# New step orders in the attention and the recurrent block, and the loops of three blocks written out

### What does this kernel compute?

```python
# layer 0: grouped-query attention, 32 query heads, 8 key heads of 16
scores = jnp.einsum('bkgld,bksd->bkgls', q, k) * scale + mask
out = jnp.einsum('bkgls,bksd->bkgld', jax.nn.softmax(scores, axis=-1), v) @ Wo + bo
x = layer_norm(out + hidden_state) * gamma + beta
# layer 1: non-local block, softmax over 512 x 512 for each sample
f = jnp.einsum('bci,bcj->bij', phi, theta)
y = jnp.einsum('bij,bjo->bio', jax.nn.softmax(f, axis=-1), g_x)
w_y = jnp.einsum('oc,btc->bot', Wz, y) + bz
x = gamma * (w_y - mean) * rsqrt(var + EPS) + beta + x   # mean, var over all samples
# layer 2: recurrence with a decay w, then a feed-forward part
xm = xa[:, :, None] + sx[:, :, None] * (maa_stack + xxx)  # gives r, k, v, w, g
def step(s, rkvw):
    a = k_t[..., :, None] * v_t[..., None, :]
    out = jnp.einsum('bhi,bhij->bhj', r_t, u * a + s)
    return (a + w_t[..., :, None] * s, out)
x1 = x + group_norm(out) * g @ Wo.T
x = x1 + sigmoid(xr2 @ Wfr.T) * (square(relu(xk2 @ Wfk.T)) @ Wfv.T)
# layer 3: attention with 16 heads over 128 keys, then GELU MLP of width 2048
hidden = attention(layer_norm(x), context) @ cproj_w + cproj_b + x
x = hidden + gelu(layer_norm(hidden) @ fc_w + fc_b) @ proj_w + proj_b
```

### What does the change do?

The slots of phase A become a new order: the slot borders mean nothing there, only the order and the offsets. Steps `ta3`, `tb3` and `fs1` move to an earlier turn's list (offsets 0, 0 and -1), `wy0` to a later one (-2). Phase B gets a new order: among others `stats` of the first norm moves from slot 1 to slot 2, `g0x` ahead of `whiten` and `n1` in slot 3, `shift` from slot 3 to behind `gn_div` in slot 4, `sum3` and `k1x` to other slots, and the second norm's `stats` from slot 9 to 10. Phase C keeps its order. In all three phases every engine's loop is replaced by a Python loop, so that all turns are written out with constant waits. Two waits are added in phase A: TensorE waits for the late weights ahead of `q0`, and VectorE for the previous product before it takes the next reciprocal.

```diff
--- before.py
+++ after.py
@@ -151,11 +151,10 @@
 
 
     SLOTS = [
-        [("sc0", 0), ("ta3", -1), ("cT", 1), ("tb3", -1), ("k", 1), ("fs1", -2), ("pv3", -1), ("th0", -1), ("xT", 1), ("fTa1", -2), ("fTb1", -2),
-         ("xb1", -1)],
-        [("sc1", 0), ("o1", -1), ("ta0", 0), ("y1", -2), ("tb0", 0), ("f0", -1), ("v", 1), ("n1", -1), ("pv0", 0), ("fr0", -1), ("wy1", -2)],
-        [("sc2", 0), ("ta1", 0), ("tb1", 0), ("q0", 1), ("fs0", -1), ("pv1", 0), ("th1", -1), ("fTa0", -1), ("fTb0", -1), ("xb0", 0)],
-        [("sc3", 0), ("o0", 0), ("ta2", 0), ("y0", -1), ("tb2", 0), ("f1", -1), ("q1", 1), ("n0", 0), ("pv2", 0), ("fr1", -1), ("wy0", -1)],
+        [("sc0", 0), ("fTa1", -2), ("fTb1", -2), ("cT", 1), ("pv3", -1), ("th0", -1), ("sc1", 0), ("k", 1), ("xT", 1)],
+        [("ta0", 0)],
+        [("tb0", 0), ("f0", -1), ("o1", -1), ("q0", 1), ("y1", -2), ("n1", -1), ("fr0", -1), ("sc2", 0), ("wy0", -2), ("ta1", 0), ("tb1", 0), ("fs0", -1), ("pv0", 0), ("pv1", 0), ("v", 1), ("th1", -1), ("fTa0", -1), ("sc3", 0), ("ta2", 0), ("fTb0", -1), ("wy1", -2), ("xb0", 0), ("tb2", 0), ("xb1", 0), ("f1", -1), ("fr1", -1), ("y0", -1), ("fs1", -1), ("pv2", 0), ("o0", 0), ("ta3", 0), ("n0", 0), ("tb3", 0)],
+        [("q1", 1)],
     ]
     OFF = {s: off for slot in SLOTS for s, off in slot}
     ITEMS = {}
@@ -260,12 +259,7 @@
                         else:
                             skip(i + 1, s)
 
-            for i in (-1, 0, 1):
-                turn(Turn(None, add=i), i % 2, True)
-            with eng.Fori(0, (N - 4) // 2) as reg:
-                for u in range(2):
-                    turn(Turn(reg, 2, 2 + u), u, False)
-            for i in range(N - 2, N + 2):
+            for i in range(-1, N + 2):
                 turn(Turn(None, add=i), i % 2, True)
 
         def skipped(eng, who):
@@ -391,12 +385,7 @@
                 for dst, name in [(wthT[:, part], "L1_WthetaT"), (wphT[:, part], "L1_WphiT"), (wzT[part, :], "L1_WzT"), (ci[part, :], "L1_ci")]:
                     sp.dma_start(dst, dram[name]).then_inc(*loaded_rest.up(16))
             sp.dma_start(vec[:, :], dram["vecs"][:, 0:KC]).then_inc(*loaded_rest.up(16))
-            for i in (-1, 0, 1):
-                turn(Turn(None, add=i), i % 2, True)
-            with sp.Fori(0, (N - 4) // 2) as reg:
-                for u in range(2):
-                    turn(Turn(reg, 2, 2 + u), u, False)
-            for i in range(N - 2, N + 2):
+            for i in range(-1, N + 2):
                 turn(Turn(None, add=i), i % 2, True)
             sp.wait_ge(kept_loaded.sem, kept_loaded.seen)
             for g in range(G):
@@ -489,6 +478,8 @@
                             mm = nc.tensor.matmul(bank[:, g * P:g * P + P], cT[:, c, g * T:g * T + T], wv[:, c, :], start=(c == 0), stop=(c == KC - 1))
                     mm.then_inc(*ring.filled.up())
                 elif s[0] == "q":
+                    if g == 0:
+                        pe.wait_ge(loaded_rest.sem, loaded_rest.seen)
                     bank = fill(j, s, moved=[("xT", 1)])
                     for m in range(2):
                         at = (2 * g + m) * P
@@ -665,6 +656,8 @@
                     if (j + -1).exists():
                         dve.wait_ge(*full(j + -1, "o%d" % g))
                     bank = take(dve, j, s)
+                    if n or (j + -1).exists():
+                        dve.wait_ge(*(out(j, "pv%d" % (n - 1)) if n else out(j + -1, "pv%d" % (NR - 1))))
                     nc.vector.reciprocal(rec[:, :], bank[:, 2 * T:4 * T]).then_inc(*den_inverted.up())
                     dve.wait_ge(*den_inverted(j, n + 1))
                     nc.vector.tensor_tensor(attT[g][:, 2 * (n % 2):2 * (n % 2) + 2, :], bank[:, 0:2 * T].rearrange("p (c t) -> p c t", c=2),
@@ -756,22 +749,22 @@
 
     LAG = {"p": 1, "l": 0, "f": -1, "e": -2}
     SLOTS_OF = [
-        [("e", "fv0"), ("p", "x2"), ("l", "v0x")],
-        [("e", "fv1"), ("p", "stats")],
-        [("l", "u"), ("l", "v0y"), ("l", "ut")],
-        [("p", "whiten"), ("f", "gn_mean"), ("p", "n1"), ("l", "v1"), ("l", "g0x"), ("f", "gn_var"), ("p", "shift")],
-        [("f", "gn_div"), ("l", "g0y"), ("l", "g1x"), ("l", "g1y"), ("f", "gate")],
-        [("p", "h"), ("l", "own0"), ("p", "a0")],
+        [("p", "x2"), ("e", "fv0"), ("l", "v0x")],
+        [("e", "fv1")],
+        [("l", "u"), ("l", "v0y"), ("p", "stats"), ("l", "ut")],
+        [("l", "g0x"), ("p", "whiten"), ("p", "n1"), ("f", "gn_mean"), ("f", "gn_var"), ("l", "v1")],
+        [("f", "gn_div"), ("p", "shift"), ("l", "g0y"), ("l", "g1x"), ("l", "g1y"), ("f", "gate")],
+        [("p", "h"), ("p", "a0"), ("l", "own0")],
         [],
         [("p", "a1")],
-        [("f", "o0"), ("f", "o1")],
-        [("p", "td"), ("p", "sum3"), ("p", "k0x"), ("f", "stats")],
-        [("p", "sum2"), ("p", "w"), ("p", "k0y"), ("p", "k1x")],
-        [("f", "whiten"), ("p", "k1y"), ("f", "n2")],
-        [("p", "m4"), ("p", "r0"), ("l", "own1")],
-        [("f", "shift"), ("p", "r1"), ("p", "first")],
+        [("f", "o0"), ("f", "o1"), ("p", "sum3")],
+        [("p", "td"), ("p", "k0x")],
+        [("p", "w"), ("f", "stats"), ("p", "k0y")],
+        [("f", "whiten"), ("l", "own1"), ("p", "k1x"), ("p", "k1y"), ("f", "n2"), ("p", "sum2")],
+        [("p", "m4"), ("p", "r0"), ("f", "shift")],
+        [("p", "r1"), ("p", "first")],
         [("p", "uk"), ("f", "fk0")],
-        [("f", "fk1"), ("f", "fr0"), ("f", "fr1")],
+        [("f", "fr0"), ("f", "fk1"), ("f", "fr1")],
     ]
 
     def fills(kind, step):
@@ -1166,10 +1154,8 @@
 
             for n in EARLY:
                 mixed(n)
-            with sp.Fori(0, (N - 4) // 2) as reg:
-                for u in range(2):
-                    turn(Turn(reg, 2, 2 + u), u, False)
-            turn(Turn(None, add=N - 2), 0, True)
+            for n in range(2, N - 1):
+                turn(Turn(None, add=n), n % 2, True)
             before = Turn(None, add=N - 1)
             wait(x2_saved.all(before))
             wait(xn_ready[0].all(before))
@@ -1947,10 +1933,8 @@
                     else:
                         skip(i + 1, s)
 
-            turn(Turn(None, add=-1), True)
-            with eng.Fori(0, NG - 1) as reg:
-                turn(Turn(reg), False)
-            turn(Turn(None, add=NG - 1), True)
+            for i in range(-1, NG):
+                turn(Turn(None, add=i), True)
 
         def skipped(eng, who):
 
@@ -2022,10 +2006,7 @@
             weight(loaded_att, W["cproj_w"], "cproj_w")
             weight(loaded_mlp, fc_w, "fc_w")
             weight(loaded_mlp, proj_w, "proj_w")
-            turn(Turn(None, add=-1), True)
-            with sp.Fori(0, NG - 2) as reg:
-                turn(Turn(reg), False)
-            for i in range(NG - 2, NG):
+            for i in range(-1, NG):
                 turn(Turn(None, add=i), True)
             for g in range(G):
                 sp.wait_ge(*stored[g](NG - 1, 16))
```

### What does the profiler show before the change?

The page is one execution under the profiler, slowest core; times in us unless marked ns, Lnnn a source line. Parts: engine busy times, 40 slices in busy tenths (PEclk is TensorE's granted clock), DMA queues, the critical chain, the costliest instruction groups (busy, mean ns, idle before and its releaser), DMA issues. The chain is left out here.

```text
span 4187.9 us, 78498 instructions
## 1 busy us (share of the span) xinstructions
PE 3971.5 (95%) x30176; PEld 2492.2 (60%) x30176; DVE 2254.8 (54%) x2705; ACT 1503.1 (36%) x2622; POOL 1405.5 (34%) x1178
## 2 busy tenths in 40 slices
PE   6999999997999999999999999978999999999998
PEld 5666666664666666666666667644544544545443
DVE  3666666664267777766777774325433434434430
ACT  2555555554234434444344433212222322312220
POOL 2333333342254555554554553103121211211210
PEclk8999999998999999999999999988999999999999
DMA  3221222211411001000110002132011010110100
GB/s 102 77 82 65 70 79 79 67 65 66 138 70 51 31 31 41 31 31 31 34 45 33 31 31 83 71 109 109 1 42 37 5 41 3 39 42 1 42 10 10
DMA packets 123637, 212.18 MB, mean 51 GB/s; under 512 B 19296, under 2 KB 39776, under 8 KB 121760
## 3 DMA queue, kind: packets, MB, share of 16 engines
q1 hardware_dynamic: 120736, 200.80, 13.9%
q10 hardware_dynamic: 2560, 6.29, 0.4%
HBM read 125.24 MB, written 67.11 MB: 46 GB/s over the span
## 5 line engine op out<-in xcount | busy, mean ns | idle before, releaser
L2118 PE MATMUL c_pR<-c_proj_w,c_fcT 128*128 128x512 f32 x1024 | 460.0, 597 | 7.2 <-PEq L1965 3.2
L2058 PE MATMUL c_pR<-s_Wfr,c_fc_w 128*128 128x512 f32 x1024 | 458.8, 598 | 5.7 <-ACTq L1965 1.9
L1661 DVE COPY_PREDICATED b_A<-b_mask,b_pS 128x2048 f32<-128x2048 uint32 x96 | 304.4, 3171 | 184.7 <-PE b_pS L1316 183.7
L718 POOL TENSOR_TENSOR a_S<-a_S,a_negmax 128x2048 f32<-128x2048 f32 x64 | 230.9, 3608 | 489.9 <-DVE a_negmax L652 489.9
L1814 POOL TENSOR_TENSOR b_R<-b_R,b_Wh 128x512 f32<-128x512 f32 x192 | 220.1, 1146 | 503.8 <-PE b_pS L1316 503.8
L2058 PEld LDWEIGHTS c_pR<-s_Wfr,c_fc_w 128*128 128x128 f32 x1024 | 191.9, 191 | 246.1 <-issue 241.4
L2118 PEld LDWEIGHTS c_pR<-c_proj_w,c_fcT 128*128 128x128 f32 x1024 | 189.2, 190 | 235.3 <-issue 224.1
L2128 ACT ACTIVATE c_fcT<-c_pR,s_vec 128x512 f32<-128x512 f32 x128 | 88.0, 688 | 609.7 <-PE c_pR L2058 580.9
L2229 DVE TENSOR_TENSOR c_res<-c_res,c_pR 128x512 f32<-128x512 f32 x128 | 88.0, 688 | 399.8 <-PE c_pR L2118 374.9
L2255 POOL TENSOR_TENSOR c_S<-c_S,c_negmax 128x1024 f32<-128x1024 f32 x64 | 121.3, 1895 | 524.3 <-DVE c_negmax L2201 524.3
L1316 PE MATMUL b_pS<-b_R,b_kT 32*128 32x128 f32 x6144 | 228.2, 285 | 42.1 <-POOL b_kT L1819 27.6
(11 more groups left out here) (262 smaller groups left out, 7843.7 us busy)
## 6 DMA issues: line engine op xcount, KB each, us to landing
a_c<-ctx SPq DMA_DIRECT2D x16, 512.0 KB, 4.0
a_x<-x SPq DMA_DIRECT2D x16, 512.0 KB, 5.0
a_kexp<-a_kT SPq DMA_DIRECT2D x512, 16.0 KB, 1.8
mid_cT<-a_cT SPq DMA_DIRECT2D x16, 512.0 KB, 2.6
a_xl<-x SPq DMA_DIRECT2D x32, 256.0 KB, 2.7
a_cl<-ctx SPq DMA_DIRECT2D x32, 256.0 KB, 3.1
mid_x<-a_xl SPq DMA_DIRECT2D x32, 256.0 KB, 3.0
mid_wy<-a_wy SPq DMA_DIRECT2D x32, 256.0 KB, 2.1
```

The source lines that it names most:

```text
L718: nc.gpsimd.tensor_tensor(S[n % 2][:, :, :], S[n % 2][:, :, :], negmax[n % 2][:, :].unsqueeze(2).to_broadcast([P, RH, T]), ALU.add)\
L1661: nc.vector.copy_predicated(A[:, :, :].rearrange("p q (n two h) -> p q n two h", two=2, h=h)[:, :, :, 1, :], masks[h][:, :].bitcast(U32).r ...
L2058: mm = nc.tensor.matmul(bank, w[:, c, at * P:at * P + P], src[:, c, :], start=(c == 0), stop=(c == KC - 1))
L2118: mm = nc.tensor.matmul(bank, fcT[part % 2][:, m, g * T:g * T + T], proj_w[:, KC * part + m, :], start=(m == 0), stop=(m == KC - 1))
```

### How fast was the old version?

| what | before |
|---|---|
| median of 3 executions | 4185.63 us |
| lowest and highest | 4185.54 and 4189.92 us |
| the profiled execution's own time | 4189.92 us |
| its span | 4187.9 us |
| TensorE busy | 3971.5 us (95%) |
| VectorE busy | 2254.8 us (54%) |
| ScalarE busy | 1503.1 us (36%) |
| GpSimd busy | 1405.5 us (34%) |
| instructions | 78498 |

### What did the forecast say?

The prediction took TensorE to bound all three phases, busy for 3971.5 of 4187.9 us. Its sum was 4185.6 - 11 - 3 - 25 = 4146.6, say 4147 us, with a range of 4115 to 4185.

### Did it help?

New time over old: 1.0088, so slower.

The changed kernel takes 4223.56 us against 4185.59 us before: a ratio of 1.0088, 95% interval 1.0072 to 1.0104. It is slower by 38 us, where 4147 us was forecast, with a range of 4115 to 4185. One of the four executions with the step put back, further down, took 6792.87 us at a granted clock of 0.558, and the ratio given there leaves it out.

What follows compares the result with a forecast made beforehand.

Steps and rivals of the forecast that it cites:

- TensorE's 216 us of idle time: All three phases: only this idle time can be won, most of it where one phase drains and the next fills.
- The loops' edges in phase A: Phase A: TensorE waits 12.9 us in all at the loop's edge; written out, about 11 us of it goes.
- fills and drains: Where one phase drains and the next fills: the change hardly shortens this, so nothing was taken.
- The added waits on late weights and on the previous product: Phase A: the added waits are for work that is long done.
- The new order in phase A: Phase A: the wait for the exponentials, 7.9 us in 15 waits, gets more matmuls ahead of it; 3 us taken.
- scale k ahead of the first norm's power: Phase B, slot 3: scaling is done before TensorE arrives, ending 27.6 us in 16 waits; 25 us taken.
- the other waits of the turn: Phase B: small waits for hidden layer, turned output and second sample's R stay, as their neighbours in the list do.
- Written-out loops: Phase B: the sum holds no term for a cost of writing out the loops.
- The strongest way to a slower kernel: Phase B: first norm's shift behind group norm's division costs 45 us, second norm's statistics 20, giving 4212; slower 0.11.
- Phase C was to gain under 2 us: Phase C: it keeps its order, and its loop edges cost under 2 us.

### Why was the prediction wrong?

The main cause of the slower kernel is a wait in SyncE's list of transfers. The new order of phase A computes `wy0` (the product with `Wz` in layer 1, for a turn's first sample) one turn later than the old one did, while SyncE still stores it at the end of the earlier turn. SyncE works through its list in order, so it stood still until the middle of the next turn, and the load of the residual tile `xl` was issued too late behind it. VectorE adds the output projection `o0` to that tile and so frees a bank in PSUM; the bank came free late, and TensorE, whose transposes need it, waited 75.5 us in 13 turns. With only the store moved one turn later in SyncE's list the kernel took 4123.4 us in place of 4223.6; with `wy0` alone put back to its old turn it took 4125.7 us; with `wy0` alone moved in the kernel before, that one took 4362.1 us (one execution) in place of about 4184.

Point by point:

- **Only TensorE's 216 us of idle time were to be won, as no matmul goes.** Wrong. With the store moved in the changed kernel the span is 63.2 us shorter than before, and 40.9 us of that is busy time of the same matmuls (3971.5 to 3930.6 us); idle time gave 22.3 us. They ran less at the lower clock (a mean granted clock of 0.987 against 0.981), and in another order.
- **The loops' edges in phase A were to bring 11 us.** Right in direction, too small. With the loops written out and the old orders, phase A became 20.7 us shorter, 16.6 us of it in the turns. The five edges' gaps are 12.2 us, and three of them cost slower matmuls besides.
- **The sum had no term for a new wait in phase A: the new order there was to bring 3 us, and fills and drains nothing.** The missing term is the step that failed: the loss through SyncE's list was put at nothing without a reason. Its range let new waits eat most of the gain, and no more. The prediction followed TensorE's list against the other compute engines and took transfers as given. It never laid the new offsets beside SyncE's list, although the diff leaves the order of that list alone, and a step that becomes later while its consumer stays put can be a new wait. From the run with written-out loops to the changed kernel phase A grew by 71.6 us, from 1031.3 to 1102.9 us. This is -30.0 us for the new order (1001.3 us with the store moved) and +101.6 us for SyncE's wait. The added waits on late weights and on the previous product cost nothing that shows: with the store moved, a turn with both has no idle time.
- **The new order in phase A was given 3 us, for an earlier release by the exponentials.** Too small by far: it gave 30. The waits for the exponentials, still 7.4 us with the loops written out and the old orders, are gone with the new order. With the store repaired, a turn took 57.21 us against 58.70 us for the old order written out, of which 0.32 us was idle time and 1.17 us was TensorE's busy time. The rest of the 30 us lies at the fill and the drain: from the last turn's first scores to phase B it took 120.9 us in the old order and 113.0 us in the new one. Fills and drains, taken as nothing, thus gave about 11 us.
- **In phase B, GpSimd was to scale k ahead of the first norm's power (its reciprocal root), whose statistics move one slot later; the scores of slot 3 would no longer wait, which brings 25 us.** The mechanism was right: that wait fell from 27.6 us to 1.4, and in one turn GpSimd now scales k at 1765.43 us and begins the power at 1768.63. The sum was not, since the other waits of the turn did not stay as they were, as the prediction had it: the second sample's first scores wait 1.36 us for `b_o` in place of 0.84 us for R (`own0` now stands behind `a0` in VectorE's list, and holds back the addition that frees the scores' banks), the transposes of the first norm wait 1.00 us for `b_xn`, whose statistics are now what is late, and `g0x` waits 0.40 us for `b_usum`. Idle time of a turn was 3.8 us before and 3.9 us after. Nonetheless phase B came out 12.4 us shorter, and in its 13 regular turns no wait is over 1.4 us and no matmuls are slowed: 93.6 us each, against 93.8 or 95.2 to 95.4 before. Against the old order written out, with 95.5 us a turn, the new one is worth 21.4 us with the store moved (1786.5 to 1765.1 us). That this is near the prediction's 25 us is luck: the turn lost no idle time to speak of, and what it gained is mostly matmuls that were no longer slowed.
- **Written-out loops were given no cost in phase B.** Wrong by the traces: with the old order the phase took 1786.5 us, against 1775.2 in the kernel before and 1773.3 in that kernel with `wy0` alone moved.
- **The strongest way to a slower kernel was to be the later shift of the first norm in phase B, with 4212 us.** No wait for it is in the list of the kernel after. The slower side came from an engine that the prediction had not looked at.
- **Phase C was to gain under 2 us.** It gained 2.1.

The path of the loss in the trace of the changed kernel, first the waits of TensorE for the addition to `xl`, then those of SyncE for `wy0` (total us, times, longest):

```profile
PE a_pR L431 <- DVE a_xl L668: 75.5, 13, 7.2
```

```profile
SPq L285 <- ACT a_wy L616: 475.2, 15, 40.1
```

The Trainium skill bears on SyncE's wait. Its page "DMA: Bandwidth & Descriptors", section "Anatomy of one DMA — SWDGE (gpsimd) path", on transfers that GpSimd issues, says that the wait on a semaphore is done by the issuing sequencer before it dispatches, and not by the DMA engines, which only consume their queues. The trace agrees for those that SyncE issues: for 33 us SyncE issues nothing, then 39 issues, from the store to the load of `xl`, follow within 25.3 us. The load of `xl` waited behind a store that it has nothing to do with.

The wait grew by its consequences. In the changed kernel a turn with a wait of 5.43 us had another 1.95 us of slower matmuls, at a mean granted clock of 0.95 against 1.00; the 16 matmuls of `q1` behind it took 4.92 us in place of 3.62. Estimated from this one turn, 13 such turns make 25 us, which is about the step from 75.5 us of waits to 101.6 us of time.

### What carries over to other kernels?

When steps are reordered on the compute engines, lay the new order beside every in-order list that feeds or drains them, the one of transfers above all: a step that becomes one turn later needs its store to become so too, or everything behind that store in the list is late. SyncE's idle time is no loss by itself; look instead at what stands behind the wait, and how long those issues take until the load that someone needs.

When a wait goes, ask which one ends next: here one wait of 1.84 us a turn went, smaller ones of 1.36, 1.00 and 0.40 us came or grew, and the turn's idle time stayed as it was. What it gained was matmuls at full clock. And test a large change in parts: by the traces the written-out loops were worth -11 us over the three phases (-5 by the medians), the order in A -30, that in B about -24 and one store +102, and their sum of about +36 hid each.

### What did the runs show of the hardware?

**Short gaps slow the matmuls behind them, sometimes.** Once a turn of phase B TensorE waited before the scores of slot 3: waits of 1.84 to 1.89 us were followed by slower matmuls in seven of 13 turns of the kernel before, and waits of 1.88 to 2.24 us in all 13 turns of the kernel with written-out loops and old orders. In the changed kernel no wait in the regular turns is over 1.4 us, and each takes 93.6 us. But in its first turns a wait of 1.99 us and, four matmuls later, one of 1.43 us had slower matmuls behind them as well: the next 32, scores of the scan, took 2.09 us in place of 1.17, at a granted clock of 0.50. The same phase, one turn each, of the kernel with written-out loops and old orders, and of the changed kernel:

```profile
1674.97:1770.47 95.50, 91.30 (x876) 64.56 (x875) 66.53 (x87) 40.13 (x70) 50.11 (x51) 0.98 0.10 34
```

```profile
1699.06:1792.69 93.63, 89.69 (x875) 63.37 (x875) 67.80 (x88) 39.73 (x71) 51.43 (x50) 1.00 0.10 34
```

Of the 1.87 us between them 1.61 us are busy time, the same matmuls on a clock that stood for a while at the lower of its two levels (1.2 and 2.4 GHz): in a turn whose wait for the scores of slot 3 ended at 1607.5 us, the granted clock from 1609.0 to 1611.0 us is 0.50. The page "TensorE: Matmul & The Clock Gate" of the Trainium skill, section "Part 1: The HAM clock gate (the "warmup" mystery)", describes a gate that puts TensorE on 1.2 GHz when it was idle and on 2.4 GHz again when it has been busy. The trace agrees: after the idle 1.88 us eight transposes take 1.97 us, and 14 us later 1.04 us. What length of a wait brings this on is left open, and that the waits cause it is argued from their place alone: in six turns of the kernel before one of 1.84 or 1.85 us was followed by no slower matmul.

**Written-out code was not free, and not dear.** The run with written-out loops has 73096 instructions against 78498 and its phase B was 11.3 us longer all the same. It shows 16 waits, the longest 1.1 us and 16.9 us in all, with no releaser but `issue`, in the place where the kernel before waits 0.84 us for GpSimd, and the slower matmuls are there in each of its 13 regular turns. Whether the code's form or the phase of the waits to each other decides this was not tried and stays open.

**The order of steps alone changes TensorE's busy time.** The new order of phase A does the same matmuls in 57.21 us a turn in place of 58.38, at a granted clock of 1.00 in both. The traces show where part of the 1.17 us lies. A group of matmuls takes a little longer until the next one starts when that one is of another shape (the pair in front of the sizes, such as `128*32`). The 16 matmuls of `v` take 1.98 us in the old order, with a `128*32` group behind them, and 1.89 in the new one, with a `128*128` group behind them; within the new order's turn, eight transposes of `f` take 0.96 us ahead of a `32*128` group and 0.87 ahead of a `128*128` one. The old order changes the shape 23 times in a turn, the new one 18 times, so this is worth about 0.5 us, an estimate from these rows. The rest stays open.
